# Two layers of cross-attention: every low half of an input piece on VectorE, none on GpSimd, and tables of orders with rows by phase

### Which function is being tuned?

```python
def layer(query, key_value, Wq, bq, Wk, bk, Wv, bv, Wo, bo, gamma, beta):
    Q, K, V = (split_heads(a @ W.T + b) for a, W, b in ((query, Wq, bq), (key_value, Wk, bk), (key_value, Wv, bv)))
    attn = softmax(einsum('bhqd,bhkd->bhqk', Q, K) / sqrt(32), axis=-1)
    ctx = merge_heads(einsum('bhqk,bhkd->bhqd', attn, V))
    x = query + ctx @ Wo.T + bo
    return (x - mean(x)) * rsqrt(var(x) + 1e-5) * gamma + beta

x = layer(x, ctx_1024, *L0)          # x (8, 224, 512), ctx_1024 (8, 750, 512)
return layer(x, ctx_1024, *L1)
```

### What does the change do?

VectorE makes the low half of every piece, whichever raw buffer it lies in, and GpSimd of none; GpSimd keeps the low halves of the exponentials. The tables of orders have 32 rows in place of 12: 4 for each of 8 phases (item 0, item 1, items 2 to 6, item 7, item 8, item 9, items 10 to 15, the tail), and nearly every order in them is a new one. The store of an item's result waits for each half of the rows by itself. Of the tables a few rows are shown: the third slot of the first item and of the middle ones, and for TensorE also the first row, those of items 9 and 10 on, and the last two.

```diff
@@ -31,71 +31,172 @@
 
 
 LAG = 3
+PHASES = [0, 1, 2, 2, 2, 2, 2, 3, 4, 5, 6, 6, 6, 6, 6, 6, 7]
 PE_STEPS = table(
...
-    "Y9 V0 X0 M1 V1 X1 Y10 X2 S0 Y11 X3 K0 S1 X4 X5 Y0 Y1 S2 K1 S3 X6 Y2 X7 Y3 M0 Q X8 S4 Y4 V2 S5 X9 X10 Y5 Y6 S6 Y7 X11 Y8 S7",
...
+    "V0 V1 K0 K1 Q V2",
+    "Y9 X0 M1 X1 Y10 V0 S0 X2 X3 Y11 Y0 S1 V1 S2 X4 K0 Y1 X5 S3 X6 K1 X7 M0 Y2 Q Y3 S4 Y4 T0 Y5 X8 S5 Y6 X9 V2 X10 S6 Y7 Y8 X11 T1 S7",
+    "Y9 V0 X0 M1 X1 V1 S0 Y10 X2 X3 Y11 S1 K0 Y0 S2 X4 Y1 X5 Y2 S3 X6 Y3 Q M0 K1 S4 X7 X8 Y4 Y5 Y6 X9 S5 V2 S6 Y7 Y8 X10 X11 S7",
+    "V0 Y9 M1 X0 V1 X1 Y10 S0 Y11 X2 X3 K0 S1 Y0 X4 X5 Y1 S2 K1 S3 X6 X7 Y2 Y3 M0 Q X8 S4 Y4 V2 S5 X9 X10 Y5 Y6 S6 Y7 X11 Y8 S7",
+    "V0 X0 Y9 M1 Y10 Y11 X1 S0 V1 S1 X2 K0 X3 S2 K1 S3 X4 Y0 V2 Y1 M0 X5 Y2 X6 Y3 Y4 S4 Q Y5 S5 X7 O0 X8 X9 S6 O1 X10 Y6 Y7 X11 Y8 S7",
...
+    "Y9 Y10 Y11",
+    "O0 O1")
...
 DVE_STEPS = table(
...
-    "S0 V0 S1 S2 K0 S3 V1 K1 P0 Q S4 S5 S6 S7 V2 N0 N2 N3 P1 N4 P2 P3 N5",
-    "V0 S0 V1 S1 N0 S2 K0 S3 P0 N2 K1 Q S4 S5 N3 N4 S6 N5 S7 V2 P1 P2 P3",
...
+    "S0 V0 S1 K0 V1 S2 S3 K1 Q P0 S4 S5 S6 S7 V2 P1",
+    "V0 S0 V1 S1 K0 N0 S2 S3 N2 K1 Q S4 S5 S6 V2 S7 N3 N4 N5",
...
 POOL_STEPS = table(
...
-    "X0 X1 X2 X3 X4 X5 X6 X7 X8 X9 X10 X11 P1 P0 P2 P3",
-    "X0 X1 X2 X3 X4 X5 X6 X7 X8 X9 X10 X11 P1 P0 P2 P3",
...
+    "X0 X1 X2 X3 X4 X5 X6 X7 X8 X9 X10 X11",
+    "X0 X1 X2 X3 X4 X5 X6 X7 X8 X9 X10 X11",
...
 SP_STEPS = table(
...
-    "H1 E0 P0 E1 P1 E2 H0 L P2 P3",
...
+    "L H1 E0 E1 H0 E2",
...
@@ -164,7 +265,7 @@
 
         def at(self, g):
 
-            return g + UNITS * (1 - self.first + self.tail)
+            return g + UNITS * PHASES[self.lo]
 
         def exists(self, g, lag):
 
@@ -438,9 +539,9 @@
 
             def store_result(it, count):
 
-                sp.wait_ge(out_ready, count)
                 dst = out[it.i - 2 - B] if it.lo > B + 1 else x1[it.i - 2]
                 for t in range(2):
+                    sp.wait_ge(out_ready, count - 1 + t)
                     sp.dma_start(dst[t * QH:(t + 1) * QH, :], y_sb[0:QH, t, :]).then_inc(out_stored, 16)
 
             for turn in range(2):
@@ -856,8 +957,7 @@
 
             def split_piece(it, piece):
                 n, kind, m = piece
-                if it.raw(n)[0] == 0:
-                    split_lo(*it.raw(n), kind, m, raw_slot(it, n, kind))
+                split_lo(*it.raw(n), kind, m, raw_slot(it, n, kind))
 
             def row_maxima(v, t):
                 j, qt = divmod(t, 2)
@@ -981,16 +1081,6 @@
 
         @block.gpsimd
         def _(pool):
-            def split_lo(turn, k, kind, m, place):
-                pool.wait_ge(raw_hi[turn], k + 1)
-                hi, lo = piece_targets(kind, m)
-                nc.gpsimd.tensor_tensor(lo, piece_raw(kind, m, place), f32(hi), ALU.subtract).then_inc(raw_split[turn], 1)
-
-            def split_piece(it, piece):
-                n, kind, m = piece
-                if it.raw(n)[0] == 1:
-                    split_lo(*it.raw(n), kind, m, raw_slot(it, n, kind))
-
             def exponentials_lo(v, c):
                 hi_ready(pool, v, c)
                 pool.wait_ge(exp_done, v * PAIRS + (c + 1))
@@ -1033,7 +1123,6 @@
             for it in items():
                 for g in range(UNITS):
                     u = it.i * UNITS + g
-                    pieces = pieces_of(it, g)
                     for step in POOL_STEPS[it.at(g)]:
                         if not it.does(g, step):
                             continue
@@ -1042,10 +1131,8 @@
                             exponentials_lo(u - 2, n)
                         elif kind == "B":
                             add_bias(it, n)
-                        elif kind == "R":
+                        else:
                             reciprocal_root(it.i)
-                        else:
-                            split_piece(it, pieces[n])
                     if it.tail and g == 3:
                         reciprocal_root(it.i + 1)
 ```

### What did one profiled run look like?

One profiled execution on the slowest core, in us unless ns is written; L12 is line 12 of the kernel. 1 busy time (PEld: TensorE's weight loads), 2 busy tenths in 40 slices (PEclk: granted clock), 3 DMA queues, 4 the chain that ended last, 5 costly groups with the idle time before them and its releaser, 6 DMA issues.

```text
span 1495.4 us, 31387 instructions
## 1 busy us (share of the span) xinstructions
PE 1441.6 (96%) x10944; PEld 1378.8 (92%) x10944; DVE 973.5 (65%) x1457; ACT 1074.5 (72%) x2354; POOL 1053.5 (70%) x936
## 2 busy tenths in 40 slices
PE   6999999999999999999999999999999999999995
PEld 5899999999999999999999999999999999999983
DVE  4466666767657576676866657666676757657564
ACT  3577777777767777777777777777777777777763
POOL 2477776768677676777767768677777767777663
PEclk9799999999999999999999999999999999999997
DMA  6557646655656646657557566556557457555532
GB/s 181 100 120 124 151 101 119 141 94 139 119 119 128 109 115 121 146 128 154 111 128 156 128 137 134 92 135 110 127 105 132 102 98 156 99 117 132 103 64 56
DMA packets 141323, 180.65 MB, mean 121 GB/s; under 512 B 43240, under 2 KB 96616, under 8 KB 141168
## 3 DMA queue, kind: packets, MB, share of 16 engines
q1 hardware_dynamic: 141168, 178.64, 57.9%
HBM read 56.64 MB, written 11.24 MB: 45 GB/s over the span
## 4 chain that ended last, share of the span: by engine, by line
PE 39%; DMA 4%; SPq 3%; ACT 2%; DVE 1%; issue 1%; POOL 1%; DVEq 0%; POOLq 0%; ACTq 0%
PE proj L545 7%; PE proj L547 7%; PE proj L546 7%; PE sc L648 5%; PE pv L663 5%; PE pv L664 4%; DMA q_stack<-stage_hi 3%; PE sc L626 3%; PE sc L627 2%; SPq L455 2%; SPq L457 1%; POOL e_lo L998 1%; DMA sums<-pv_sb 1%; ACT e_hi L793 1%; ACT e_ring L796 1%
## 5 line engine op out<-in xcount | busy, mean ns | idle before, releaser
L998 POOL TENSOR_TENSOR e_lo<-e_ring,e_hi 125x448 fp32r<-125x448 f32 x756 | 902.6, 1211 | 345.7 <-ACT e_ring L796 276.5
L865 DVE TENSOR_REDUCE row_max<-sc 112x1 fp32r<-112x752 f32 x512 | 479.8, 937 | 359.0 <-PE sc L627 357.3
L793 ACT ACTIVATE e_hi<-sc 125x448 fp32r<-125x448 f32 x768 | 420.9, 548 | 151.9 <-PE pv L664 92.0
L796 ACT ACTIVATE e_ring<-sc 125x448 f32<-125x448 f32 x768 | 424.3, 552 | 1.0 <-DVE e_lo L919 1.0
L663 PE MATMUL pv<-e_hi,v_sb 125*65 125x224 f32 x1536 | 352.4, 267 | 9.5 <-POOL e_lo L998 8.4
L664 PE MATMUL pv<-e_lo,v_sb 125*65 125x224 f32 x1536 | 350.3, 266 | 0.0
L648 PE MATMUL sc<-q_stack,k_stack 128*125 128x224 f32 x1536 | 281.5, 277 | 1.1 <-ACT e_ring L796 0.5
L648 PEld LDWEIGHTS sc<-q_stack,k_stack 128*125 128x125 f32 x1536 | 233.5, 188 | 7.1 <-ACT e_ring L796 4.6
L545 PE MATMUL proj<-w_hi,c_hi 128*125 128x256 f32 x768 | 222.1, 289 | 9.3 <-DVE w_lo L855 6.7
L663 PEld LDWEIGHTS pv<-e_hi,v_sb 125*65 125x65 f32 x1536 | 210.1, 137 | 16.3 <-issue 13.8
L547 PE MATMUL proj<-w_lo,c_hi 128*125 128x256 f32 x768 | 217.5, 283 | 0.0
(11 more groups left out here) (80 smaller groups left out, 2200.7 us busy)
## 6 DMA issues: line engine op xcount, KB each, us to landing
k_stack<-stage_hi SPq DMA_DIRECT2D x256, 187.5 KB, 4.4
k_stack<-stage_lo SPq DMA_DIRECT2D x128, 187.5 KB, 4.9
raw<-in_ctx_t SPq DMA_DIRECT2D x62, 375.0 KB, 4.1
q_stack<-stage_hi SPq DMA_DIRECT2D x256, 56.0 KB, 4.3
pv_wide<-pv_sb SPq DMA_DIRECT2D x128, 112.0 KB, 2.6
raw<-in_w_pieces SPq DMA_DIRECT2D x28, 256.0 KB, 3.1
q_stack<-stage_lo SPq DMA_DIRECT2D x128, 56.0 KB, 4.1
pv_wide<-inverse SPq DMA_DIRECT2D x64, 112.0 KB, 2.5
```

What stands on the lines that cost most here:

```text
L793: nc.scalar.activation(e_hi[:, c % 4, :], src, ACT.Exp, scale=SCALE).then_inc(e_hi_act, 1)
L796: nc.scalar.activation(e_ring[0:KEYS, c % 3, :], src, ACT.Exp, scale=SCALE).then_inc(exp_done, 1)
L865: nc.vector.tensor_reduce(row_max[0:QH, j // 2, qt, j % 2:j % 2 + 1], sc[0:QH, 0:2, 0:SPAN], AX.XY, ALU.max).then_inc(max_done, 1)
L998: nc.gpsimd.tensor_tensor(e_lo[:, c % 4, :], e_ring[0:KEYS, c % 3, :], f32(e_hi[:, c % 4, :]), ALU.subtract).then_inc(e_lo_pool, 1)
```

### What were the times without the change?

| | before |
|---|---|
| time, median of 3 runs (lowest to highest) | 1499.13 us (1497.86 to 1500.06) |
| the profiled execution's own time | 1497.14 us |
| its span in the trace | 1495.4 us |
| TensorE matmul busy | 1441.6 us (96%) |
| VectorE busy | 973.5 us (65%) |
| ScalarE busy | 1074.5 us (72%) |
| GpSimd busy | 1053.5 us (70%) |
| mean granted clock of TensorE | 0.988 |

### Faster or slower?

Change in run time: +2.2%.

| | before | after |
|---|---|---|
| time, median of 4 runs each (lowest to highest) | 1498.54 us (1497.86 to 1500.06) | 1532.41 us (1528.98 to 1533.14) |
| the profiled execution's own time | 1497.14 us | 1528.98 us |
| span in the trace | 1495.4 us | 1527.1 us |
| ratio to before, 95% interval | | 1.022 (1.0202 to 1.0238) |

What follows compares the result with a forecast made beforehand. The prediction took TensorE's matmuls to bound the kernel; 5 + 2 + 1 - 2 = 6 us off gave 1493 us, between 1485 and 1500 us 8 times in 10, with a chance of 0.14 of slower by over 0.2%.

Steps and rivals of the forecast that it cites:

- Matmuls bound the kernel, so no order of steps gains there.: Middle stretch: TensorE's matmuls are busy for 89.73 of 90 us, so no order of steps gains there.
- Rows by phase give 2 us in the stretches that a common order serves badly.: Some three stretches such as around item 7, where weights are exchanged: 3 us of gaps taken back, 2 of its own.
- The start and the end are chains whose steps stay nearly the same, 1 us together.: Start and end of the kernel: 1 us gained together, half of it from the earlier store.
- Most of GpSimd's 8.4 us goes, say 5.: TensorE's 8.4 us of waits for exponentials' low halves: 5 us gained, as none stands behind a 1.81 us piece.
- 2 us for row maxima behind more VectorE work.: Loss of 2 us set against the gains, for row maxima that wait behind more VectorE work.
- The way to the other side: Added pieces and new orders double the 6.5 us maxima wait, projections cost as much, half the gain fails: about 1506 us.

### Why was the prediction wrong?

The prediction said 1493 us, 6 us faster; the kernel took 1532.41 us, 33.9 us slower. The main cause is the new orders and not the move: with the new orders alone, GpSimd keeping its pieces, the kernel took 1526.64 us (ratio 1.0177), and with the move alone 1507.41 us (1.0064). The largest part of the orders that was found is one transfer issued late: with two steps of one row of the transfer queue swapped, and nothing else, the changed kernel fell to 1520.16 us, by 12.3 us, of which its trace puts 6.6 us on the unit of work that the transfer held up.

- **"Matmuls bound the kernel, so no order of steps gains there."** True as far as it went: before, TensorE was busy for 89.73 of 90 us in the middle. The step that failed is what was made of it. An order that cannot gain was priced as one that cannot lose, though 44 slots of the middle got new rows. TensorE is that busy only as long as the other engines' steps land ahead of it: with VectorE's old rows beside everyone else's new ones in the middle items, its waits for row maxima were 61.1 us and the kernel took 1620.19 us. With the old rows of all engines put back in the middle items alone, the time of the changed kernel fell by 16.8 us to 1515.58 us.
- **How the late transfer reaches TensorE.** In the third slot of items 2 to 6 the broadcast of the inverse sums was put behind the stack transfers, and so went out 9.4 us after the inverse had been stored. VectorE serves its steps in the order they stand in, so in item 5 it waited for 3.06 us with a row maximum behind. The two last steps of the normalisation then ran beside GpSimd's work and took 1.09 and 2.42 us, TensorE idled for 4.37 us, and then it ran at 1.2 GHz for 5 us. In all, this unit took 32.6 us for 24.1. The same wait was 0.87 to 1.97 us in the other four of these items, and their units were not slow. The Trainium skill, page "TensorE: Matmul & The Clock Gate", section "Architectural detail: the array is 16× 32×32, not 1× 128×128", says that VectorE and ScalarE are strict first-in, first-out queues; the trace agrees, as the scores of the maximum that TensorE wanted were done at 531.60 us and VectorE stood idle until 532.51 us, and still this maximum started at 536.40 us, 0.1 us before the recorded end of the normalisation's last step. With the broadcast ahead of the stack transfers the last step took 0.45 us and the unit 26.0 us; what the wait and what the slow last step cost, each by itself, no run tells.
- **"Rows by phase give 2 us in the stretches that a common order serves badly."** They gave nothing: over items 7 to 9 the changed kernel fell behind by 1.9 us more. With the old rows put back there and in the first two items and the tail, the kernel took 1527.26 us, too near to the changed kernel to tell.
- **"The start and the end are chains whose steps stay nearly the same, 1 us together."** This failed at the start. At the first slot of item 1 the changed kernel was 7.4 us behind, and two others with the same rows there were 7.5 us (old rows in the middle items) and 5.0 us behind (two steps swapped), while two with the old rows there were 2.3 us (the move alone) and 0.5 us behind. Over the end it lost 0.6 us more.
- **"Most of GpSimd's 8.4 us goes, say 5."** This failed as well. With every piece taken from GpSimd, TensorE's wait for its exponentials was 8.7 us with the old orders and 10.1 us with the new ones. So those waits did not come from the pieces.
- **"2 us for row maxima behind more VectorE work."** The move alone left that wait as it was, 6.6 us for 6.5, and cost 1.5 us in the middle items. The wait that counted, 21.3 us for 6.5, needs the new orders: with them and GpSimd keeping its pieces it was 14.9 us.
- **The way to the other side** named these maxima, and gave 1506 us. Its own terms, 13 us of waits against half of the 8 us gained, give 1508 us. The engine was right and the cause only in part: it named the added pieces beside the orders, and did not price idle time that is followed by half the clock, or a transfer.

What stays open: of the 33.9 us, the late transfer has between 6.6 us (its unit in the trace) and 12.3 us (by the medians), and the move at most 8.6, of which 5.7 us fell in a slot where the experiment's own placement of a weight's low half made TensorE wait. The rest, some 13 to 24 us, lies in the rest of the new orders, up to 7 us of it at the start, without being put down to single steps. The store that waits for each half by itself stood in every kernel with new orders, and no run changed it alone. Giving one side's rows back alone in the middle items did not help: VectorE's alone made 1620.19 us, with 4.7 to 5.8 us of waiting for the late broadcast in each of items 2 to 6, and TensorE's and ScalarE's with GpSimd's 1583.16 us.

### What carries over to other kernels?

When the bound engine is over 99% busy in a stretch, a new order has little to win there and much to lose: price it by what it puts behind a wait, above all a step that waits for a transfer and stands ahead of one that TensorE needs in a queue served in order. Orders of several engines are one object: check each row against its partners, and look for a transfer that is issued long after its source is ready. Change where work runs and in what order in two steps, for here the first cost 0.6% by itself and the second 1.8%.

### What was unexpected of the hardware?

- One idle stretch of 4.37 us was followed by 5 us of TensorE at a granted clock of 0.50 (1.2 GHz), and the same 16 matmuls took 4.95 us that took 2.62 us at the full clock with the two steps swapped. So the idle time cost over 2 us more after it had ended. The Trainium skill, page "TensorE: Matmul & The Clock Gate", section "What's actually happening", says that the throttled state is the default and that activity lifts it; this trace agrees, with 0.50 right behind the idle stretch and 0.96 in the next 5 us.
- In the changed kernel the last step of the normalisation took 0.42 to 0.45 us in all 26 places where GpSimd was idle beside it, 1.0 us in the median of 22 where GpSimd was busy for over 90% of it, and 2.42 and 2.58 us in the two where GpSimd's bias addition ran. The 2.42 us stand in the slow unit of this kernel, and again in that of the kernel with GpSimd keeping its pieces and in that of the one with the old rows in the special items. The Trainium skill, page "GPSIMD Engine Reference", section "1. Specifications", says that GpSimd shares its way into SBUF with VectorE and that they contend where VectorE has two SBUF inputs; this step has two, and the trace agrees. No run took that collision away by itself.
- VectorE was busy for only 22 us more, though its low halves of loaded pieces went from 57.6 to 107.4 us: the two steps over the rows of the result (112 by 512) took 79.5 us before and 59.6 us after. In both traces such a step took 0.71 to 0.75 us wherever GpSimd was idle beside it, and up to 1.6 us beside GpSimd. That points to GpSimd, and no run tests it by itself.
